# Attention scores of two heads issued in turn on 32 rows of TensorE each

**Profiler page.** One profiled execution on the slowest core, in us unless ns is written; L12 is line 12 of the kernel. 1 busy time (PEld: TensorE's weight loads), 2 busy tenths in 40 slices (PEclk: granted clock), 3 DMA queues, 4 the chain that ended last, 5 costly groups with the idle time before them and its releaser, 6 DMA issues.

```text
span 305.4 us, 5795 instructions; the slowest of 8 cores (296.8 to 305.4 us)
## 1 busy us (share of the span) xinstructions
PE 287.7 (94%) x2246; PEld 214.8 (70%) x2246; DVE 210.0 (69%) x466; ACT 190.2 (62%) x390; POOL 76.8 (25%) x96
## 2 busy tenths in 40 slices
PE   8978996999999999999999999999989889989994
PEld 3475795877777777776777677786656579867882
DVE  4246677788888888898887988888400173738875
ACT  1433320666666676676676586676678757996980
POOL 5297400020140140140140222150140150004422
PEclk9987557699999999999999999999999989999999
DMA  5175881810600510320330150010021000053001
GB/s 124 41 150 154 186 159 36 186 31 2 178 24 0 143 54 0 115 77 3 94 98 2 44 149 0 13 60 3 2 79 62 0 2 0 3 137 141 0 2 34
DMA packets 9138, 19.76 MB, mean 65 GB/s; under 512 B 1803, under 2 KB 4588, under 8 KB 9110
## 3 DMA queue, kind: packets, MB, share of 16 engines
q1 hardware_dynamic: 9110, 19.39, 24.1%
HBM read 12.62 MB, written 3.75 MB: 54 GB/s over the span
## 4 chain that ended last, share of the span: by engine, by line
PE 81%; DMA 7%; ACT 4%; DVE 4%; SPq 1%; issue 1%; POOL 0%; DVEq 0%; ACTq 0%; POOLq 0%
PE ps_a L502 20%; PE ps_y L537 16%; PE ps_s L467 13%; PE ps_m L692 3%; PE ps_m L467 3%; PE ps_a L510 2%; PE ps_a L625 2%; PE ps_a L626 2%; ACT probs L811 2%; PE ps_a L629 2%; DMA q<-gate_rows 2%; PE ps_s L658 2%; PE ps_s L655 2%; PE ps_s L581 2%; PE ps_s L589 2%; PE ps_s L656 2%
## 5 line engine op out<-in xcount | busy, mean ns | idle before, releaser
L974 DVE TENSOR_REDUCE max_x<-ps_a 128x1 f32<-128x400 f32 (+1 forms) x256 | 130.7, 568 | 32.4 <-PE ps_a L502 31.9
L811 ACT ACTIVATE probs<-ps_s 128x512 f32<-128x512 f32 (+1 forms) x209 | 105.4, 563 | 58.6 <-PE ps_s L467 41.8
L502 PE MATMUL ps_a<-kx,q 96*128 96x400 f32 (+3 forms) x256 | 103.1, 418 | 3.4 <-DMA kx<-k_parts 1.9
L502 PEld LDWEIGHTS ps_a<-kx,q 96*128 96x128 f32 (+1 forms) x256 | 52.7, 208 | 29.6 <-DVE max_x L974 18.5
L467 PE MATMUL ps_s<-q,kx 128*128 128x256 f32 x310 | 63.6, 293 | 1.6 <-DMA q<-shift_t 1.6
L467 PEld LDWEIGHTS ps_s<-q,kx 128*128 128x128 f32 x310 | 55.9, 195 | 4.5 <-issue 2.4
L537 PE MATMUL ps_y<-probs,v 128*9 128x256 f32 (+1 forms) x832 | 55.4, 380 | 1.2 <-POOL probs L1262 0.8
L1262 POOL TENSOR_SCALAR_AFFINE_SELECT probs<-probs 128x512 f32<-128x512 f32 x16 | 10.2, 636 | 102.3 <-ACT probs L811 102.1
L537 PEld LDWEIGHTS ps_y<-probs,v 128*9 128x9 f32 (+1 forms) x832 | 17.2, 89 | 20.8 <-ACT probs L811 3.8
L1041 DVE TENSOR_TENSOR kx<-probs,q 128x512 fp32r<-128x512 f32 (+1 forms) x20 | 14.0, 709 | 10.3 <-ACT q L890 10.1
L1270 POOL CAST up_hi<-w_raw 128x512 fp32r<-128x512 f32 x9 | 5.5, 610 | 61.9 <-DMA w_raw<-in_ffn_w 36.1
(11 more groups left out here) (167 smaller groups left out, 420.7 us busy)
## 6 DMA issues: line engine op xcount, KB each, us to landing
w_raw<-in_ffn_w SPq DMA_DIRECT2D x8, 512.0 KB, 4.1
kx<-k_rows SPq DMA_DIRECT2D x12, 232.1 KB, 3.7
kx<-k_parts SPq DMA_DIRECT2D x9, 232.1 KB, 4.1
k_rows<-probs SPq DMA_DIRECT2D x3, 512.0 KB, 7.6
q<-q_rows SPq DMA_DIRECT2D x28, 48.0 KB
q<-gate_rows SPq DMA_DIRECT2D x2, 512.0 KB, 6.6
probs<-gate_rows SPq DMA_DIRECT2D x2, 512.0 KB, 8.4
ctx_in<-in_ctx_t SPq DMA_DIRECT2D x2, 406.5 KB
```

The source lines that it names most:

```text
L502: mm = pe.matmul(out[:, 0:width], q_n[rows, i, CROSS, qt * P:(qt + 1) * P], kx[rows, g, k0:k0 + width], start=True, stop=True)
L811: act.activation(probs[:, s % 2, i, 0:n], score_banks[score_bank(number)][:, 0:n], ACT.Exp, scale=SCALE).then_inc(exp_done, 1)
L974: nc.vector.tensor_reduce(out, src, AX_X, ALU.max).then_inc(unit_reduced, 1)
```

**Old kernel.**

| what | before |
|---|---|
| median of 3 runs | 306.9 us (306.65 to 323.04) |
| profiled execution | 307.18 us, span of the slowest core 305.4 us |
| busy share of the span | PE 94%, weight loads 70%, DVE 69%, ACT 62%, POOL 25% |
| chain that ended last | PE 81%, DMA 7%, ACT 4%, DVE 4% |
| of the chain, by line | units L502 20%, pv L537 16%, scores L467 13% |
| VectorE's maxima, L974 x256 | 130.7 us busy, 32.4 us idle before them, 31.9 of it for units L502 |
| TensorE busy, 60 to 210 us | 30.0 us in each 30 us, granted clock 1.00 |

**Task.**

```python
scale = np.float32(1.0 / np.sqrt(D))                       # D = 8
att = jnp.einsum('bhqd,bhkd->bhqk', q, k) * scale          # 256 x 256, causal
att = jnp.where(causal[None, None], att, -jnp.inf)
y = jnp.einsum('bhqk,bhkd->bhqd', jax.nn.softmax(att, axis=-1), v)
attc = jnp.einsum('bhqd,bhkd->bhqk', qc, kc) * scale       # 256 x 1601
y = y + jnp.einsum('bhqk,bhkd->bhqd', jax.nn.softmax(attc, axis=-1), vc)
...
x = x + jnp.tanh(g_xattn[0]) * attention(layernorm(x), ctx)
x = x + jnp.tanh(g_ffn[0]) * experts(layernorm(x))
```

**Patch.** Each head's rows now lie in 32 partitions of its own: row a of dimension d is 4d + a, with a = 3 for the shift (two of its eight rows are used, the others are zeros in the queries and ones in the keys). Scores of two heads are issued in turn on 32 rows each, every second round of the loop. Units go on reading all 128 rows. The stored query rows grow from three to four parts, the fourth written as zeros at the start; the whole key tile of a group is set to ones ahead of its loads; the shift goes into the query tile with four DMAs and not one.

```diff
-HEAD_ROWS = 3 * D
-SHIFT = GROUP * HEAD_ROWS
+HEAD_ROWS = 4 * D
+SHIFT = 3
...
-                    sp.dma_start(kx[a:SHIFT:3, g, 0:KEYS].bitcast(F32), k_rows[rows, part, :]).then_inc(kx_in[g], DMA)
+                    sp.dma_start(kx[a:P:4, g, 0:KEYS].bitcast(F32), k_rows[rows, part, :]).then_inc(kx_in[g], DMA)
...
+                    if a == 0:
+                        sp.wait_ge(ones_set, g + 1)
+                    sp.dma_start(kx[a:P:4, g, cols].bitcast(F32), k_parts[rows, part, cols]).then_inc(done, DMA)
...
-                dst = q[n % QSLOTS][SHIFT:SHIFT + 2, :, :, :].bitcast(F32).rearrange("p i s n -> p (i s n)")
-                sp.dma_start(dst, shift_t[:, :].bitcast(F32)).then_inc(shift_in, DMA)
+                for i in range(GROUP):
+                    dst = q[n % QSLOTS][i * HEAD_ROWS + SHIFT:(i + 1) * HEAD_ROWS:16, i, :, :].bitcast(F32)
+                    sp.dma_start(dst.rearrange("p s n -> p (s n)"), shift_t[8 * i:8 * i + 8, :].bitcast(F32)).then_inc(shift_in, DMA)
...
+            for b in range(B):
+                sp.dma_start(q_rows[b, :, 3, :, :], q[0][:, GROUP - 1, :, :].bitcast(F32)).then_inc(zero_rows_stored, DMA)
+            sp.wait_ge(q_zeroed, 1)
...
+            sp.wait_ge(zero_rows_stored, B * DMA)
...
-            def scores(s, k):
-
-                n, d = divmod(s, STEPS)
-                g, i, number = n % GROUPS, k, GROUP * s + k
+            def score_bank_free(s, k):
+
+                number = GROUP * s + k
                 if number < BANKS:
                     pe.wait_ge(*read_by["s", number])
                 elif score_bank(number) == SMALL_BANK:
@@ -455,23 +462,36 @@
                     pe.wait_ge(unit_reduced, NU * NG)
                 else:
                     pe.wait_ge(exp_done, bank_before(number) + 1)
-                if s < GROUPS * STEPS and d == 0 and k == 0:
-                    pe.wait_ge(ones_set, g + 1)
-                    pe.wait_ge(pads_set, 1)
-                if d == 0 and k == 0:
-                    pe.wait_ge(shift_in, (n + 1) * DMA)
-                out, q_i = score_banks[score_bank(number)], q[n % QSLOTS][:, i, :, :]
+
+            def scores(s, first):
+
+                n, d = divmod(s, STEPS)
+                g, pair = n % GROUPS, (first, first + 1)
+                for k in pair:
+                    score_bank_free(s, k)
+                if d == 0 and first == 0:
+                    if n < GROUPS:
+                        pe.wait_ge(pads_set, 1)
+                    pe.wait_ge(shift_in, (n + 1) * GROUP * DMA)
+                out = [score_banks[score_bank(GROUP * s + k)] for k in pair]
+                rows = [slice(k * HEAD_ROWS, (k + 1) * HEAD_ROWS) for k in pair]
+                q_k = [q[n % QSLOTS][r, k, :, :] for r, k in zip(rows, pair)]
+                k_k = [kx[r, g, :] for r in rows]
                 if d < STEPS - 2:
                     for c in range(PAIR):
                         k0 = T + (PAIR * d + c) * P
-                        mm = pe.matmul(out[:, c * T:(c + 1) * T], kx[:, g, k0:k0 + P], q_i[:, CROSS, :], start=True, stop=True)
+                        for j in range(2):
+                            mm = pe.matmul(out[j][:, c * T:(c + 1) * T], k_k[j][:, k0:k0 + P], q_k[j][:, CROSS, :], start=True, stop=True)
+                            if c == PAIR - 1:
+                                mm.then_inc(scores_ready, 1)
                 else:
                     own, at = (0, T) if d == STEPS - 2 else (1, 0)
                     if own == 0:
-                        pe.matmul(out[:, 0:T], kx[:, g, KW - P:KW], q_i[:, CROSS, :], start=True, stop=True)
-                    mm = pe.matmul(out[:, at:at + T - own * P], kx[:, g, own * P:(own + 1) * P], q_i[:, SELF, own * P:T],
-                                   start=True, stop=True)
-                mm.then_inc(scores_ready, 1)
+                        for j in range(2):
+                            pe.matmul(out[j][:, 0:T], k_k[j][:, KW - P:KW], q_k[j][:, CROSS, :], start=True, stop=True)
+                    for j in range(2):
+                        pe.matmul(out[j][:, at:at + T - own * P], k_k[j][:, own * P:(own + 1) * P], q_k[j][:, SELF, own * P:T],
+                                  start=True, stop=True).then_inc(scores_ready, 1)
...
-                rows = slice(0, P if n == 0 else SHIFT)
                 out, q_n = ps_a[:, number % BANKS, :], q[n % QSLOTS]
                 if kind == "cross":
                     width, k0 = (QW, T + kc * QW) if kc < QUARTERS - 1 else (LAST_W, KEYS - LAST_W)
-                    mm = pe.matmul(out[:, 0:width], q_n[rows, i, CROSS, qt * P:(qt + 1) * P], kx[rows, g, k0:k0 + width],
+                    mm = pe.matmul(out[:, 0:width], q_n[:, i, CROSS, qt * P:(qt + 1) * P], kx[:, g, k0:k0 + width],
...
-                scores(0, k)
                 unit(1, EARLY - GROUP + k)
+                if k % 2 == 1:
+                    scores(0, k - 1)
 
             for s in range(ALL):
                 n, units = ahead(s)
@@ -745,8 +764,8 @@
                             unit(n, u)
                     if k == GROUP - 1 and d == 1 and done > 0:
                         turn_y(done - 1)
-                    if s + 1 < ALL:
-                        scores(s + 1, k)
+                    if s + 1 < ALL and k % 2 == 1:
+                        scores(s + 1, k - 1)
...
+            nc.gpsimd.memset(kx[:, 0, 0:KEYS].bitcast(F32), 1.0).then_inc(ones_set, 1)
...
-            nc.gpsimd.memset(kx[SHIFT:P, 0, 0:KEYS].bitcast(F32), 1.0).then_inc(ones_set, 1)
-            pool.wait_ge(ones_set, 1)
...
-                nc.gpsimd.memset(kx[SHIFT:P, g, 0:KEYS].bitcast(F32), 1.0).then_inc(ones_set, 1)
+                nc.gpsimd.memset(kx[:, g, 0:KEYS].bitcast(F32), 1.0).then_inc(ones_set, 1)
...
-    q_rows = nc.dram_tensor("q_rows", [B, C, 3, 2, T], F32, kind="Internal").ap()
+    q_rows = nc.dram_tensor("q_rows", [B, C, 4, 2, T], F32, kind="Internal").ap()
```

More of the change, by code:

```diff
@@ L182, in layer @@
         neg_max = sb("neg_max", [P, GROUP, 2, 2])
-        shift = sb("shift", [P, 2, GROUP * 4], F32R)
+        shift = sb("shift", [P, GROUP, 2, 4], F32R)
         shift_t = sb("shift_t", [2 * GROUP * 4, P], F32R)
@@ L262, in layer @@
         cross_q_stored, own_q_stored, later_q_stored = sem("cross_q_stored"), sem("own_q_stored"), sem("later_q_stored")
+        zero_rows_stored = sem("zero_rows_stored")
         first_q_in, first_own_in = [sem(f"first_q{i}_in") for i in range(GROUP)], sem("first_own_in")
@@ L327, in load_keys @@
                         sp.wait_ge(ck_lo, NCK)
-                    sp.dma_start(kx[a:SHIFT:3, g, cols].bitcast(F32), k_parts[rows, part, cols]).then_inc(done, DMA)
+                    if a == 0:
+                        sp.wait_ge(ones_set, g + 1)
+                    sp.dma_start(kx[a:P:4, g, cols].bitcast(F32), k_parts[rows, part, cols]).then_inc(done, DMA)
             def store_queries(b, kinds, done):
@@ L379, in _ @@
             sp.wait_ge(q_zeroed, 1)
+            for b in range(B):
+                sp.dma_start(q_rows[b, :, 3, :, :], q[0][:, GROUP - 1, :, :].bitcast(F32)).then_inc(zero_rows_stored, DMA)
+            sp.wait_ge(q_zeroed, 1)
             sp.wait_ge(cq_lo, 1)
             for a, part in enumerate(QUERY_PARTS):
-                sp.dma_start(q[0][a:HEAD_ROWS:3, 0, CROSS, :].bitcast(F32), q_parts[0:D, 0, part, CROSS, :].bitcast(F32)
+                sp.dma_start(q[0][a:HEAD_ROWS:4, 0, CROSS, :].bitcast(F32), q_parts[0:D, 0, part, CROSS, :].bitcast(F32)
                              ).then_inc(first_q_in[0], DMA)
@@ L482, in unit @@
                         pe.wait_ge(kx_in[0], 3 * DMA)
-                        pe.wait_ge(ones_set, 1)
                     if u % HEAD_UNITS == 0 and u < GROUP * HEAD_UNITS:
@@ L509, in unit @@
                     for h in range(2):
-                        mm = pe.matmul(both[:, h, 0:(qt + 1) * P], q_n[rows, i + h, SELF, own], kx[rows, g, 0:(qt + 1) * P],
+                        mm = pe.matmul(both[:, h, 0:(qt + 1) * P], q_n[:, i + h, SELF, own], kx[:, g, 0:(qt + 1) * P],
                                        start=False, stop=(h == 1), skip_group_check=True)
@@ L548, in shift_job @@
                 after_read("m", shift_t_done, n + 1)
-                pe.transpose(ps_m[0:8 * GROUP, 0:P], shift[:, :, :].rearrange("p a n -> p (a n)").bitcast(F32),
+                pe.transpose(ps_m[0:8 * GROUP, 0:P], shift[:, :, :, :].rearrange("p i a n -> p (i a n)").bitcast(F32),
                              ident[:, :]).then_inc(shift_ps, 1)
@@ L827, in shift_rows @@
                 if n > 0:
-                    act.wait_ge(shift_in, n * DMA)
+                    act.wait_ge(shift_in, n * GROUP * DMA)
                 act.activation(shift_t[:, :], ps_m[0:8 * GROUP, 0:P], ACT.Copy).then_inc(shift_t_done, 1)
@@ L983, in shift_parts @@
                 dve.wait_ge(neg_done, n + 1)
-                flat = neg_max[:, :, :, :].rearrange("p i s t -> p (i s t)")
```

(8 more changed lines are left out.)

**Estimate beforehand.** TensorE was taken to set the pace, with VectorE's 20.3 us of waits capping any gain. Overlap gains and tiling losses cancel, and 1 to 2 us for the start give 309 us, range 295 to 323.

**Outcome.** Slower: a run takes 14.2% more time than it did.

The changed kernel takes 351.4 us against 307.7 us: 1.142 times as long (95% interval 1.135 to 1.150). The 307.7 us include one run more than the table ahead. The profiled execution's slowest core spans 350.4 us.

A forecast was written before the change was run, and what follows sets the result against it.

The forecast's parts named there:

- Four shift DMAs should hide behind two steps: Shift store once a group: its four DMAs were expected to hide behind the two steps between shift and use.
- The forecast's sum: TensorE's step: 0.47 us gained by overlapping scores against about 0.45 us lost to tiling changes, so gain and loss cancel.
- Two heads overlap on separate rows: Scores on TensorE: eight would take about 0.49 us a step, not 0.96, if two heads overlap.
- A change of tiling costs 0.125 us: TensorE between full-array and tiled matmuls: about 0.125 us a change, from 0.11 and 0.14 lost around pv.
- 3.6 changes: Tiling changes added to a TensorE step on average: five or six, not two, costing about 0.45 us a step, 29 us in all.
- the 0.47 gained: Gain a step from overlapped scores on TensorE, 30 us in all, of which VectorE lets through 20.
- 1 to 2 us for the start: Kernel start: 1 to 2 us added because stored zeros and the earlier ones stand ahead of the first loads.
- The sign: Whole kernel: likeliest no real change, tilted to slower; slower had chance 0.38.
- three close chances: Whole kernel: faster by over 2% 0.27, within 2% 0.35, slower 0.38.
- the net loss by changes of tiling: TensorE's steps: entering and leaving row tiles loses 29 us in all, against 30 us gained, of which VectorE lets through 20.

**Why the prediction was wrong.**

The main cause is two parts of the change that make each other worse: the four shift DMAs and the scores on 32 rows, together 35.1 of the 43.7 us lost. With the shift of a group stored by one DMA and not four, the changed kernel falls from 351.4 to 331.5 us; with the scores back on all 128 rows as well, to 316.3; with the old order of the scores too, to 308.7, the time of before (ratio 1.001). So, undone in this order, four shift DMAs cost 19.9 us, the row tiles 15.2 and the order in pairs 7.6. With full-array scores four DMAs cost 11.6 us more than one, so 8.3 us come only where both are.

*"Four shift DMAs should hide behind two steps": wrong, and the largest miss.* In the trace of before, 3.6 us and not two steps (5 us) lie between the turn of the shift, its transpose on TensorE (99.26 us), and the first score that needs it (102.87), and about 0.2 us of them were spare: that score starts 2.58 us after the issue of the one DMA, which needed 2.36 where TensorE waited for it. In the changed kernel each of the four DMAs took 0.60 to 0.74 us of issue, in series, and TensorE waited 7.7 us for the shift on the core that spans 346.3 us.

*A term for the clock: missing.* The forecast's sum holds only at the clock of 1.00 that the trace of before shows. With scores on 32 rows the clock stayed at 1.2 GHz from 60 to 70 us, and after a wait of 1.04 us for the shift it fell back to 1.2 GHz for some 10 us. Of 42 such waits over the eight cores, in the groups between the first and the last, 15 were followed by 1.2 GHz. With four DMAs and full-array scores the pauses were 1.1 to 1.5 us, and one of 48 was, for 3.4 us; with narrow scores and no pause the clock held at 2.4 GHz. On the core that spans 346.3 us three groups with stretches at half clock took 31 to 35 us from one turn of the shift to the next, where others took 24.5 to 27.8. Which property of the narrow bursts makes the clock fall at a pause is not settled: the narrow matmuls and the gaps at their edges come together in every run. With fewer such gaps, the scores of four heads in one burst, two of ten waits for the shift were followed by half clock, one of them among the five over 0.9 us; that is too few to decide it. The Trainium skill, "TensorE: Matmul & The Clock Gate", section "HAM oscillation — how this bites in real kernels", describes a kernel in which DMA waits of about 3 to 5 us between batches of matmuls bring the clock down to its lower level. The waits here were shorter, 0.64 to 1.07 us, so that account does not cover their half clock.

*Two heads overlap on separate rows: right.* Both start together, and without the wait for the first weights two pairs start about 0.12 us apart. *A change of tiling costs 0.125 us: too small.* The forecast read one gap at each change. In the changed kernel there are two, each about 0.10 us: one before the next weights are loaded, and one until the first matmul has them. The timeline so gives 0.2 us a change, and the forecast's own sum, 3.6 changes of 0.2 less the 0.47 gained, a loss of 0.25 us a step. That is too much: at full clock, with one shift DMA and the order in pairs, a group took 25.75 us on 32 rows and 24.97 on all rows, 0.10 us in each of its eight steps, or 0.16 us a change by the same sum. With four heads in one burst, the same narrow matmuls and fewer changes, a group took 24.05 us and the kernel 319.9. The Trainium skill, "TensorEngine Tiling (Array Packing)", section "Key Properties", states that changing the mode drains TensorE; the gap of 0.10 us behind the last pair agrees.

*The order in pairs: not priced.* Scores issued in pairs on all rows, with one shift DMA, lose 7.6 us with no narrow matmul at all. The scores then wait until ScalarE has read two banks, but in a group that lost 1.26 us the trace shows one such wait, of 0.3 us; what the rest is stays open. *1 to 2 us for the start: too much.* With the new layout and start alone left, the kernel took 0.1% more than before (interval -0.1 to 0.3%).

The sign was the likeliest of three close chances, and in part luck: the net loss by changes of tiling that the forecast weighed is a small part, 4.2 us at full clock in six groups of one core. The size was missed because the sum held only TensorE's issue at full clock.

**What to carry to other kernels.**

A matmul on fewer rows can cost more than it saves in short bursts; here it did not pay in bursts of two heads or of four (331.5 and 319.9 us for 308.7 on all rows in the old order), and the longer burst cost less. Count the entries and exits of a row tile at the full gap between the last matmul of one shape and the first of the next, not at the late start alone. A small store that becomes several DMAs on one queue is several issues in series, so check it against the slack of whoever waits for its last byte. When a change adds pauses to TensorE, look at the granted clock by stretch, since a busy share near 100% can hide an engine at half clock.

**What the runs showed of the hardware.**

Not expected: 47 of 48 pauses of 1.07 to 1.48 us left the clock at 2.4 GHz among full-array units and scores, while with scores on 32 rows all six pauses of 1.02 to 1.07 us, and nine of 34 of 0.64 to 0.72 us, were followed by 1.2 GHz. Two matmuls on different 32-row strips start within 0.01 us of each other and cost the time of one, about 0.12 us for 256 columns, but entering and leaving such a burst cost some 0.2 us each by the timeline, and 0.16 on average by the time of a group. A DMA of eight short rows took SyncE 0.60 to 0.74 us to issue, about what the one DMA of all 32 rows took (0.66 to 0.75 us).
